# Another order of the statements on PE, DVE, ACT and GpSimd in an attention loop

### What is the reference?

```python
x = x + _L0_xattn_ref(_layernorm(x, axis=-1), ctx_1024, ctx_1024, Wq, Wk, Wv, Wo)
x = x + _L0_ffn_ref(_layernorm(x, axis=-1), gate_w, w1, w2)
...
scores = jnp.einsum('bhpqd,bhpkd->bhpqk', qg, kg) * scale
attn = jax.nn.softmax(scores, axis=-1)
ob = jnp.einsum('bhpqk,bhpkd->bhpqd', attn, vg)
acc = jax.ops.segment_sum(ob.transpose(2, 0, 1, 3, 4), rows, num_segments=nb)
...
return out @ Wo.T
```

### What was edited?

PE issues the transpose of the maxima ahead of the next unit's scores. DVE issues both negated parts ahead of the last steps of the division. GpSimd issues the subtraction ahead of the addition. ACT issues both exponentials ahead of the copy of the maxima. `otmp` becomes two buffers, one for each half of the heads, and the wait on `normed` is loosened by one unit.

```diff
-        otmp = beside(2 * HH * D, F32)
+        otmp = [beside(2 * HH * D, F32) for _ in range(2)]
...
 # GpSimd, body(un)
+                    if pr.exists():
+                        pool.wait_ge(p_hi, pr.u + 1)
+                        nc.gpsimd.tensor_tensor(ph[:, pr.h, 1], prob[pr.h], ph[:, pr.h, 0], ALU.subtract)\
+                            .then_inc(p_split, 1)
                     if done.exists():
...
-                        t = otmp.rearrange("p (h k d) -> p h k d", h=HH, k=2)
+                        t = otmp[done.h].rearrange("p (h k d) -> p h k d", h=HH, k=2)
...
-                    if pr.exists():
-                        pool.wait_ge(p_hi, pr.u + 1)
-                        nc.gpsimd.tensor_tensor(ph[:, pr.h, 1], prob[pr.h], ph[:, pr.h, 0], ALU.subtract)\
-                            .then_inc(p_split, 1)
...
 # DVE, norm(un, 2)
-                        if un.o >= 1:
-                            dve.wait_ge(normed, u)
+                        if un.o >= 2:
+                            dve.wait_ge(normed, u - 1)
...
 # DVE, body(un)
-                    if done.exists():
-                        norm(done, 1)
                     if nx.exists():
...
                         nc.vector.tensor_scalar(negm[:, h, 0:2 * HH], mxu[:, h, :], -1.0 / MSC, None, ALU.mult)\
                             .then_inc(negm_done, 1)
                     if done.exists():
-                        norm(done, 2)
+                        norm(done, 1)
                     if nx.exists():
                         dve.wait_ge(negm_done, u * 2 + 1)
...
+                    if done.exists():
+                        norm(done, 2)
...
 # ACT, body(un)
                     if pr.exists():
                         exps(pr, 0)
+                        exps(pr, 1)
                     if un.exists():
...
                         nc.scalar.activation(mT[0:4 * HH, h, :], psb[MI][0:4 * HH, 0:P // 2].bitcast(F16),
                                              ACT.Copy).then_inc(m_copied, 1)
                     if pr.exists():
-                        exps(pr, 1)
                         act.wait_ge(exp_done, pr.u * 2 + 2)
...
 # PE, body(un)
+                    if un.exists():
+                        u, h = un.u, un.h
+                        pe.wait_ge(negm_done, u * 2 + 2)
+                        if un.o >= 1:
+                            pe.wait_ge(m_copied, u)
+                        nc.tensor.transpose(psb[MI][0:4 * HH, 0:P // 2].bitcast(F16), negm[:, h, :], identh[:, :])\
+                            .then_inc(m_T, 1)
                     if nx.exists():
                         pe.wait_ge(ld_s[nx.r], nx.turn * 48 + 48)
...
                     if un.exists():
                         u, h = un.u, un.h
-                        pe.wait_ge(negm_done, u * 2 + 2)
-                        if un.o >= 1:
-                            pe.wait_ge(m_copied, u)
-                        nc.tensor.transpose(psb[MI][0:4 * HH, 0:P // 2].bitcast(F16), negm[:, h, :], identh[:, :])\
-                            .then_inc(m_T, 1)
-                    if un.exists():
                         pe.wait_ge(m_copied, u + 1)
```

More of the change, by code:

```diff
@@ L735, in norm @@
                     r = rec[:, h, :].rearrange("p (h k) -> p h k", k=2)
-                    t = otmp.rearrange("p (h k d) -> p h k d", h=HH, k=2)
+                    t = otmp[h].rearrange("p (h k d) -> p h k d", h=HH, k=2)
                     if step == 0:
```

### Where does the old version spend its time?

The page is one execution under the profiler, slowest core; times in us unless marked ns, Lnnn a source line. Parts: engine busy times, 40 slices in busy tenths (PEclk is TensorE's granted clock), DMA queues, the critical chain, the costliest instruction groups (busy, mean ns, idle before and its releaser), DMA issues. The chain is left out here.

```text
span 954.9 us, 26833 instructions
## 1 busy us (share of the span) xinstructions
PE 721.1 (76%) x9768; PEld 620.1 (65%) x9769; DVE 639.7 (67%) x1645; ACT 467.4 (49%) x720; POOL 358.1 (38%) x324
## 2 busy tenths in 40 slices
PE   1388764788888887442359999999999999999920
PEld 1255533677777776342149898989898989898920
DVE  5489985878787878677956565656565656454547
ACT  0577752777777777352234444444444444333300
POOL 0222202777777777240023333333333333333210
PEclk7599996999999999555569999999999999999975
DMA  9668873333333331122467511111111111111049
GB/s 301 227 221 299 299 246 96 84 79 80 77 80 76 80 77 42 45 89 79 143 207 269 173 44 44 44 40 46 38 49 42 44 39 45 40 48 43 25 164 363
DMA packets 124576, 108.00 MB, mean 113 GB/s; under 512 B 57741, under 2 KB 112015, under 8 KB 124528
## 3 DMA queue, kind: packets, MB, share of 16 engines
q1 hardware_dynamic: 117712, 89.68, 30.3%
q0 software_dynamic: 6816, 17.71, 5.9%
HBM read 77.73 MB, written 30.54 MB: 113 GB/s over the span
## 5 line engine op out<-in xcount | busy, mean ns | idle before, releaser
L1457 ACT ACTIVATE phase_region<-bank,zero,s_pre 128x512 f32<-128x512 f32 x142 | 110.4, 777 | 224.7 <-PE bank L1391 224.7
L1391 PE MATMUL bank<-phase_region,expert_weights 128*128 128x128 f16 x3408 | 205.4, 220 | 1.9 <-ACT phase_region L1449 1.9
L1413 PE MATMUL bank<-expert_weights,phase_region 128*128 x1704 | 205.4, 279 | 0.2
L1391 PEld LDWEIGHTS bank<-phase_region,expert_weights 128*128 x3408 | 199.2, 98 | 4.3 <-issue 2.4
L1413 PEld LDWEIGHTS bank<-expert_weights,phase_region 128*128 128x128 f16 x1704 | 167.0, 100 | 23.3 <-issue 0.8
L1343 POOL DMA_INDIRECT expert_out<-beside_region,attn_weights x71 | 71.9, 1013 | 269.7 <-DVE beside_region L1468 258.2
L721 POOL TENSOR_TENSOR phase_region<-phase_region 128x1024 f16<-128x1024 f32 x64 | 136.0, 2126 | 8.2 <-ACT phase_region L830 7.2
L1482 DVE TENSOR_SCALAR phase_region<-phase_region,s_hid 128x512 f16<-128x512 f32 x142 | 69.1, 487 | 91.5 <-ACT phase_region L1457 91.2
L753 DVE TENSOR_REDUCE beside_region<-bank 128x8 f32<-128x512 f32 x128 | 83.9, 658 | 48.1 <-PE bank L847 48.1
L1484 DVE SCALAR_TENSOR_TENSOR phase_region<-phase_region,s_hid 128x512 f16<-128x512 f32 x142 | 106.7, 751 | 5.1
L811 ACT ACTIVATE phase_region<-bank,pbias,s_attn 128x512 f32<-128x512 f32 x128 | 96.9, 758 | 0.3 <-POOL phase_region L721 0.3
(11 more groups left out here) (181 smaller groups left out, 1041.2 us busy)
## 6 DMA issues: line engine op xcount, KB each, us to landing
expert_weights<-in_L_ffn_w_dram SPq DMA_DIRECT2D x32, 1024.0 KB, 6.2
qk_split<-beside_region SPq DMA_DIRECT2D x64, 128.0 KB
phase_region<-qk_split SPq DMA_DIRECT2D x64, 128.0 KB, 2.4
expert_weights<-expert_out SPq DMA_DIRECT2D x8, 1024.0 KB, 13.1
v_split<-beside_region SPq DMA_DIRECT2D x8, 544.0 KB, 4.4
beside_region<-v_split SPq DMA_DIRECT2D x64, 68.0 KB, 2.3
expert_weights<-in_ctx_dram SPq DMA_DIRECT2D x4, 1024.0 KB, 10.5
residual<-in_x_dram SPq DMA_DIRECT2D x4, 1024.0 KB, 11.8
```

The source lines that it names most:

```text
L1391: last = nc.tensor.matmul(psb[tile.par * NQ + q][:, (f % SQ) * SLOTS:(f % SQ + 1) * SLOTS], w1_tile(e, a, c, f), xT[:, tile.par, 2 * s + c ...
L1413: last = nc.tensor.matmul(psb[4 + tile.par][:, 0:E], hid[:, tile.par, s, f, :], w2_tile(e, a, f), start=(n == 0), stop=(n == len(OUTPUT_TE ...
L1457: nc.scalar.activation(gel[:, q], psb[tile.par * NQ + q][:, :], ACT.Gelu, bias=zero1[:, :], scale=s_pre[:, :]).then_inc(gel_done, 1)
```

### How fast was the old version?

| quantity | value |
|---|---|
| time, median of 3 runs (lowest to highest) | 958.09 us (956.62 to 959.13) |
| profiled execution, its own time | 956.64 us |
| span of the profiled execution | 954.9 us |
| PE busy | 721.1 us (76%) |
| DVE busy | 639.7 us (67%) |
| ACT busy | 467.4 us (49%) |
| GpSimd busy | 358.1 us (38%) |
| 200 to 250 us: PE, DVE, ACT, GpSimd busy of 50 us | 42.72, 38.20, 38.21, 37.79 us |
| 250 to 300 us, the same | 42.67, 39.06, 39.24, 37.33 us |
| granted TensorE clock, 200 to 350 us | 1.00 |

### Faster or slower?

Run time went up by 4.9%.

The changed kernel takes 1005.07 us (median of 4 runs, 1003.93 to 1007.03) against 957.94 us (4 runs) on the same chip: a ratio of 1.0494, 95% interval 1.0473 to 1.0516. It is 47 us slower.

The account below looks back on a forecast made before the run. The prediction took a loop between PE and ACT in the attention stage as the bound. Cutting it was to save (3.37 - 2.95) x 60 units, about 25 us off 958, giving 933 us, range 924 to 949.

Parts of the forecast that it names:

- The bound of the kernel before: Attention stage: a loop between PE and ACT, not a full engine, sets the 3.37 us a unit.
- The gain of the new order: Attention loop: a unit falls from 3.37 to 2.95 us, times 60 steady units about 25 us.
- The new step of a unit: Scores to negated maxima about 2.3 us, some 2.65 with hand-overs and transpose; about 3.15 us in the residual unit.
- ACT's wait of 0.7 us a unit before the copy: ACT's wait before copying the transposed maxima, 0.7 us a unit, should nearly vanish with the transpose first.
- GpSimd at 2.7 us a unit: GpSimd's need without waits in the attention stage: 2.13 + 0.46 us plus gaps, about 2.7 us a unit.
- The rival named: DVE and PE strictly alternate, a projection behind each pair: about 3.65 us a unit, 975 us; chance of slower 0.08.
- the tie: On PE the transpose stands ahead of the next scores, so these wait for the negated maxima; step some 2.65 us.

### Why was the prediction wrong?

The prediction was 933 us (924 to 949), faster with a chance of 0.87. The kernel became 47 us slower, 1005.07 against 957.94 us.

**The main cause.** In the new order GpSimd's subtraction (128x1024, 2.13 us) is under way when DVE reaches its scaling of the row maxima (128x16, 0.17 us alone), which makes the first of the two negated parts, and that DVE instruction does not end until the subtraction has ended. So it went for all 37 scalings between 200 and 350 us. Its mean went from 169 to 1351 ns, and it lies on the one way to the transpose, to the next scores and to the next subtraction. A unit of the attention loop went from 3.37 to 4.17 us, times 60 units 48 us. That this is the cause is shown by runs on the changed kernel. A single added wait, which starts the subtraction only after DVE's negated parts, left all work in place and took 944.23 us (ratio 0.986 to before, interval 0.9832 to 0.9888), with the scaling at 174 ns and 3.19 us a unit. With the subtraction cut to 64 of 1024 columns it took 921.56 us.

The Trainium skill, in "SBUF — State Buffer", section "Who interferes with whom", says that a DVE `tensor_scalar` in a 2-port mode, or a DVE instruction with two SBUF inputs beside a GpSimd instruction that reads SBUF, contends with GpSimd for a shared port pair, and that the second to come "fully blocks". The traces agree: the blocked scaling ends 0.03 us after the subtraction, and the maxima, read from PSUM by a reduction, stay at 657 ns before and after. No run here shows in which mode the scaling ran.

**Step by step.**

- The bound of the kernel before, a loop between PE and ACT through the copy of the maxima that stands before the second exponential: right. In the kernel before with the narrow subtraction the pace stayed at 3.37 us a unit and ACT still waited 31.2 us for the transpose.
- The gain of the new order, 25 us from 3.37 to 2.95 us a unit: it is there in full only where GpSimd is out of the way. With the narrow subtraction in both, the old order took 952.06 us at 3.37 us a unit and the new one 921.56 us at 2.90 us, 30.5 us less.
- The new step of a unit, from the start of the next scores to the end of the second negated part about 2.3 us, and from transpose to transpose some 2.65 us (3.15 us in the unit with the residual): this step failed. It carried the DVE durations of before into a place where a GpSimd instruction overlaps them. The scaling in it takes 1.35 us in the mean where the durations of before had 0.17 us. From the start of the scores to the end of the second part are now 3.85 us (279.76 to 283.61), and from transpose to transpose 4.06 and 4.58 us. With the subtraction narrow the step measured 2.46 and 3.33 us, 5.79 us a pair where 5.8 was forecast: the sum held without the overlap, with the halves off by 0.19 and 0.18 us in opposite directions.
- ACT's wait of 0.7 us a unit before the copy "should nearly vanish": it doubled, to 55.9 us over 36 units, 1.55 us each, as the transpose waits for DVE. Even with the narrow subtraction 0.37 us a unit stayed (18.5 us over 50).
- GpSimd at 2.7 us a unit, not the bound: right for its own time, as it waits 31.2 us before the subtraction and 27.1 us before the addition. That it holds DVE up while it works was not counted at all.
- The rival named, DVE and PE strictly alternating at 3.65 us a unit and 975 us, because the scores now wait for the transpose: not the mechanism. With that order kept and the subtraction narrow the kernel took 921.56 us. With PE's scores put back ahead of the transpose, the tie was gone and the kernel still took 986.81 us with a scaling of 1155 ns.

**The warning was in the trace of before.** Its line for the scaling (shortest, median and longest ns), and three lines of the start of the stage:

```profile
L774 DVE TENSOR_SCALAR beside_region<-beside_region x64: 159/174/1621, 160.4 to 372.3; 128x16 f16<-128x16 f32 x64
```

```profile
166.88 4.21 POOL L721 TENSOR_TENSOR phase_region<-phase_region 128x1024 f16<-128x1024 f32 x2 [7.25 <-ACT phase_region L830]
...
167.42 1.62 DVE L774 TENSOR_SCALAR beside_region<-beside_region 128x16 f16<-128x16 f32 x1
169.07 2.06 DVE L780 SCALAR_TENSOR_TENSOR beside_region<-beside_region 128x16 f16<-128x16 f32 x1
```

Two subtractions back to back end at about 169.0 and 171.09 us, and the two small DVE instructions end at 169.04 and 171.13 us. In the steady state the two engines all but missed each other, as these lines of the kernel before show:

```profile
285.21 2.13 POOL L721 TENSOR_TENSOR phase_region<-phase_region 128x1024 f16<-128x1024 f32 x1
...
287.08 0.30 DVE L742 TENSOR_TENSOR beside_region<-beside_region,wcoef 128x16 f32<-128x16 f32 x1
287.30 0.16 DVE L774 TENSOR_SCALAR beside_region<-beside_region 128x16 f16<-128x16 f32 x1
```

The subtraction ends at 287.34 us, the first small DVE instruction with two SBUF inputs at 287.38 us; it took 0.30 us, against 0.16 us where it is free. Such a small hold stands in every second unit. The old order had DVE arrive just as GpSimd left.

**Which of the four moves did it.** Three were taken back one at a time from the changed kernel (DVE's was not tried, nor any move alone on the kernel before), and none brought back the old time. With GpSimd's addition put back ahead of the subtraction the scaling is 180 ns, but the subtraction comes late, PE and ACT wait for it, and the kernel takes 969.18 us. With ACT's copy put back between the exponentials the subtraction starts later, the scaling is free in one unit and caught in the next, and the kernel takes 974.82 us. For the scaling, what counts is which of the two starts first.

**What stays open.** The mean granted clock of PE fell from 1.00 to 0.91 in 200 to 350 us (a mixture of its two levels, 2.4 and 1.2 GHz), with idle stretches such as the 1.72 us before a transpose. With the subtraction held back or narrow it was 1.00. A lower clock is no condition of the loss: with ACT's copy put back it was 1.00 too, and a unit still took 3.66 us. In the changed kernel the six matmuls of one projection take 1.39 us where they took 0.82 us before, and the transpose follows 0.57 us after the negated parts are done. Such a delay shows in about every fourth unit (9 of 36), where the transposes stand 4.41 to 4.59 us apart; elsewhere they stand about 4.06 us apart. So by an estimate from these gaps some 0.5 us in 16 units, about 8 us of the loss, go through the clock. No run isolates it. The narrow subtraction also takes GpSimd out of the way to the product, so its 83.5 us against the changed kernel are not the blocking alone.

### What carries over to other kernels?

Before an order of issue is changed, list for each DVE instruction on the path what GpSimd runs in the same stretch, in the old order and in the new one, and look at the longest time of a short instruction, not at its mean: here 174 ns in the median and 1621 ns at most was a blocked instruction. If a long GpSimd instruction has slack, make it wait until the short DVE instructions on the path are through; here one such wait was worth 61 us and made the reordering a gain of 14 us. Blocked time shows as busy time of DVE, so more busy time at the same count of instructions is the sign to look for.

### What did the runs show of the hardware that was not expected?

- A DVE scaling of 128x16 from fp32 to fp16 in SBUF takes 0.17 us alone and up to 2.14 us beside a GpSimd `tensor_tensor` that started 0.02 us earlier (with PE's order put back); blocked, it ends 0.02 to 0.04 us after GpSimd does.
- GpSimd doesn't lose by it: its subtraction takes 2127 ns in the changed kernel and 2126 ns before. Where the two start almost together it can go the other way: with PE's order put back, the small DVE multiply of two SBUF inputs, 0.02 us behind a subtraction by the profile, took 2.14 or 2.15 us three times, and once 0.17 us with the subtraction at 2.18 us.
- A DVE subtraction with one input in PSUM and one in SBUF, and a reduction from PSUM, are not held up by the same GpSimd instruction. The timeline of the changed kernel with the one wait more shows both inside a subtraction that runs until 283.10 us, at 0.42 and 0.68 us, their usual lengths:

```profile
280.96 2.14 POOL L716 TENSOR_TENSOR phase_region<-phase_region 128x1024 f16<-128x1024 f32 x1 [0.51 <-DVE beside_region L780]
...
281.97 0.42 DVE L799 TENSOR_TENSOR beside_region<-bank,beside_region 128x256 f16<-128x256 f32 x1
282.31 0.68 DVE L755 TENSOR_REDUCE beside_region<-bank 128x8 f32<-128x512 f32 x1
```
